# Gated depthwise-convolution block on eight cores: loads three channels ahead on SyncE's queue, product stores on ScalarE's queue

### Which function is being tuned?

```python
# x: (4, 96, 256, 256) float32
v = group_norm(x)                              # 32 groups
v = einsum('oc,bchw->bohw', w_in, v)           # 96 -> 384 channels
v = irfft2(rfft2(patches8x8(v)) * fft_filt)    # per channel, on 8x8 patches
v = dwconv3x3(v, w_dw)
x1, x2 = v[:, :192], v[:, 192:]
h = gelu(relu(dwconv3x3(x1, w_dw3))) * relu(dwconv5x5(x2, w_dw5))
out = x + einsum('oc,bchw->bohw', w_out, h)    # 192 -> 96 channels
```

### Which lines change?

The store moves, statement for statement, from SyncE's program to ScalarE's, one channel late: `store(t - 1)` stands ahead of `gelu(t)`. SyncE's loop keeps the loads (now of channel t+3) and the matrix basis.

```diff
@@ SyncE
-            def store(t):
-                sp.wait_ge(gated, t + 1)
...
-            for t in range(D_RING - 1):
+            for t in range(D_RING):
                 load(t)
             for n in range(B_RING, PIECES):
                 load_basis(n)
             for t in range(HID):
-                if t + D_RING - 1 < HID:
-                    load(t + D_RING - 1)
-                if t:
-                    store(t - 1)
-                if t and t % CHUNK == 0:
-                    for k in range(PIECES):
+                if t % CHUNK and t + D_RING < HID:
+                    load(t + D_RING)
+                if t % CHUNK == 0:
+                    for k in range(PIECES if t else 0):
                         load_basis(t // CHUNK * PIECES + k)
-            store(HID - 1)
+                    load(t + D_RING)
@@ ScalarE
+            def store(t):
+                act.wait_ge(gated, t + 1)
+
+                left = OFF * P8
+                act.dma_start(dram(scratch["g"], t * GROW, [[KEPT, left], [1, KEPT]]), gt[0:left, t % G_RING, 0:KEPT]).then_inc(g_out[t % G_RING], 16)
+                act.dma_start(dram(scratch["g"], t * GROW + left * KEPT, [[KEPT, 128 - left], [1, KEPT]]),
+                             gt[left:128, t % G_RING, NT:TILES]).then_inc(g_out[t % G_RING], 16)
+                if t % TOPS == TOPS - 1:
+                    act.wait_ge(top_gated, t // TOPS + 1)
+                    act.dma_start(dram(scratch["g"], (t - TOPS + 1) * GROW + 128 * KEPT, [[NM, NTOP], [GROW, TOPS], [1, NM]]),
+                                  gt_top).then_inc(top_out, 16)
...
             for t in range(HID):
+                if t and t % CHUNK == 0:
+                    store(t - 1)
                 if t % CHUNK == 0:
                     for k in range(1, PIECES, 2):
                         keep_piece(act, act.copy, t // CHUNK * PIECES + k)
...
+                if t % CHUNK:
+                    store(t - 1)
                 gelu(t)
+            store(HID - 1)
```

### Where does the old version spend its time?

One profiled execution on the slowest core, in us unless ns is written; L12 is line 12 of the kernel. 1 busy time (PEld: TensorE's weight loads), 2 busy tenths in 40 slices (PEclk: granted clock), 3 DMA queues, 4 the chain that ended last, 5 costly groups with the idle time before them and its releaser, 6 DMA issues. The chain is left out here.

```text
span 1538.0 us, 25929 instructions; the slowest of 8 cores (1525.5 to 1538.0 us)
## 1 busy us (share of the span) xinstructions
PE 1153.3 (75%) x7744; PEld 1040.3 (68%) x7744; DVE 628.9 (41%) x826; ACT 565.6 (37%) x778; POOL 355.1 (23%) x1094
## 2 busy tenths in 40 slices
PE   3877999698777776777776977777777777758877
PEld 3767999598766776777776977676777767712222
DVE  3676776333434444443332344434333433312222
ACT  2554666332333333333332333333333333333333
POOL 1100000002333333333330033333333333300000
PEclk8997999899888888888888998888888888888898
DMA  9965999955555555555555645555565556589998
GB/s 240 272 173 176 335 336 331 290 166 144 146 146 145 147 144 147 148 148 154 144 152 157 177 117 147 147 146 147 143 147 148 146 148 154 137 244 307 290 298 241
DMA packets 130198, 289.42 MB, mean 188 GB/s; under 512 B 26709, under 2 KB 51882, under 8 KB 130048
## 3 DMA queue, kind: packets, MB, share of 16 engines
q1 hardware_dynamic: 122896, 262.79, 62.7%
q0 software_dynamic: 3360, 11.80, 3.0%
q10 hardware_dynamic: 3808, 13.17, 2.3%
HBM read 194.70 MB, written 93.00 MB: 187 GB/s over the span
## 5 line engine op out<-in xcount | busy, mean ns | idle before, releaser
L520 PE MATMUL psC<-y_high,mat_high 128*128 128x256 f32 x1152 | 383.4, 333 | 251.4 <-DVE mat_low L605 237.8
L601 DVE TENSOR_TENSOR y_low<-d,y_high 128x1024 fp32r<-128x1024 f32 x192 | 236.7, 1233 | 535.4 <-ACT y_high L563 459.3
L520 PEld LDWEIGHTS psC<-y_high,mat_high 128*128 128x128 f32 x1152 | 259.3, 225 | 259.6 <-issue 259.5
L563 ACT CAST y_high<-d 128x1024 fp32r<-128x1024 f32 x192 | 201.0, 1047 | 583.4 <-DMA d<-y_d 558.3
L520 PE MATMUL psC<-y_high,mat_low 128*128 128x256 f32 x1152 | 363.6, 316 | 0.0
L520 PE MATMUL psC<-y_low,mat_high 128*128 128x256 f32 x1152 | 363.3, 315 | 0.0
L520 PEld LDWEIGHTS psC<-y_high,mat_low 128*128 128x128 f32 x1152 | 260.4, 226 | 0.0
L520 PEld LDWEIGHTS psC<-y_low,mat_high 128*128 128x128 f32 x1152 | 258.7, 225 | 0.0
L714 PE MATMUL psD<-g,w_out 96*96 96x512 f32 x268 | 142.5, 688 | 45.6 <-ACT g L695 39.2
L648 POOL COPY shared<-d 128x64 f32<-128x64 f32 x192 | 55.1, 287 | 496.9 <-DMA d<-y_d 455.4
L508 PE MATMUL psC<-feat,shared 112*128 112x192 f32 x768 | 130.1, 333 | 26.0 <-DMA shared<-in_basis 25.9
(11 more groups left out here) (89 smaller groups left out, 1421.0 us busy)
## 6 DMA issues: line engine op xcount, KB each, us to landing
d<-y_d SPq DMA_DIRECT2D x384, 271.8 KB, 4.3
y_d<-y SPq DMA_DIRECT2D x64, 544.0 KB, 5.7
g<-g_d SPq DMA_DIRECT2D x33, 768.0 KB, 20.0
shared<-in_basis SPq DMA_DIRECT2D x96, 224.0 KB, 2.8
g_d<-shared SPq DMA_DIRECT2D x192, 104.0 KB
y_d<-y SPq DMA_DIRECT2D x64, 272.0 KB, 5.0
xp<-in_x_patches SPq DMA_DIRECT2D x17, 768.0 KB, 12.2
xr<-in_x_tiles SPq DMA_DIRECT2D x33, 384.0 KB, 17.0
```

The costliest lines, as they stand in the source:

```text
L520: pe.matmul(out[:, j * NT:(j + NJ - 1) * NT], mat[mk][:, t // 2 % 2, start:start + 128], parts[yk][:, q % 2 * (NJ - 1) * NT:(q % 2 + 1) * ...
L563: act.copy(split(y_high, t % H_RING), own_patches(t)).then_inc(high_set, 1)
L601: v.tensor_tensor(split(y_low, t % L_RING), own_patches(t), split(y_high, t % H_RING).bitcast(F32), ALU.subtract).then_inc(low_set, 1)
```

### What were the times without the change?

| what | value |
|---|---|
| median time of 3 runs | 1534.47 us |
| profiled execution, its own time | 1539.52 us |
| span of the slowest core (core 4) | 1538.0 us |
| spans of all cores | 1525.5 to 1538.0 us |
| busy: TensorE (PE) / VectorE (DVE) / ScalarE (ACT) / GpSimd (POOL) | 1153.3 / 628.9 / 565.6 / 355.1 us |
| share of the span, same order | 75% / 41% / 37% / 23% |
| mean DMA rate over the span | 188 GB/s |
| TensorE's wait ahead of line 520 for `mat_low` | 237.8 us |
| load of `d`, 384 DMAs of 271.8 KB, issue to landing | 4.3 us |

### What was expected?

Once the gate-and-store loop opened, TensorE was to nearly bound the convolution: 3.3 us per channel, some loss to later landings included, against 4.73 us. 192 times 1.43 us is 275 us less, so 1260 us, range 1205 to 1335.

### Did it help?

The edit saved 22.0% of the run time.

The changed kernel takes 1197.61 us (median of 4 runs, 1192.81 to 1208.76) where the kernel before takes 1533.88 us beside it: ratio 0.7796, 95% interval 0.7772 to 0.782. The highest run is a slow one (one die at a granted clock of 0.90 to 0.92, the other at 0.95), and the ratio is taken from the fast runs alone. The profiled execution spans 1195.8 us on its slowest core, 1181.2 to 1195.8 us over the eight.

What follows compares the result with a forecast made beforehand.

Steps and rivals of the forecast that it cites:

- the loop through gate and store: Convolution: store 0.9 us, load 5.2 us, rounding to gate 3.3 us make 9.46 us per two channels; the change removes gate and store.
- 3.1 us for TensorE at the full clock: Convolution: TensorE's products need 3.1 us per channel at the full clock, nearly the new bound; at that pace 313 us less.
- 0.2 us for later landings: Convolution: some loss to loads landing later, in the expected 3.3 us per channel beside TensorE's 3.1 us.
- the old pace: Convolution before the change: 4.73 us per channel, from 9.46 us per two channels in the timeline.
- closing the gaps gives clock back: TensorE in the convolution: granted clock 0.86 with gaps, 0.97 where 92% busy, so it should rise once gaps close.
- the loop of a slot: Convolution after the change: load, rounding (1.05 us) and remainder (about 1.3 us) close over three channels, about 7.6 us, 2.5 each.
- ScalarE's wait for the gate in front of the Gelu: Convolution, a way to no gain: it closes a new 4.8 us loop per channel, about 1545 us; slower given 0.03 overall.
- the DMA engines' throughput: Convolution: loads and stores of a channel, 0.72 MB, need 2.6 us at 277 GB/s, a limit close to TensorE's.

### Why the time fell further than predicted

**The main cause.** Before, SyncE's program put a wait for the gate of an earlier channel, and that channel's store, in front of each load. The load of channel t+2 could start only after the gate of channel t-2, and the gate of channel t comes after the rounding of channel t+2: one loop over two channels, 9.46 us, with TensorE idle in it. The change takes gate and store out of SyncE's program. Two kernels that differ by one line show it: with the stores on ScalarE's queue and a wait for that gate put back in front of the load the kernel took 1511.82 us, without the wait 1198.0 us. So 314 us of the 336 us are that wait; the other 22 us came with the move of the store to ScalarE's queue. This step of the prediction, that the loop through gate and store sets the pace and that the change opens it, was right.

The Trainium skill says in "DMA: Bandwidth & Descriptors" (section "Anatomy of one DMA — SWDGE (gpsimd) path") that a wait on a semaphore happens on the issuing sequencer before dispatch, and (section "Issuing engines are not separate DMA queues") that starting DMAs from several engines only saves issuing time on the sequencer. This case agrees with both: the other queue by itself, with the wait kept, gave 1.7% (1511.82 us), and the wait, taken out of the issuing program, gave 314 us.

**What was wrong: the size of the new pace.** The prediction took 3.3 us per channel, 3.1 us for TensorE at the full clock and 0.2 us for later landings, and so 275 us less. The step that failed is the 3.1 us. The changed kernel runs at 2.90 us: 192 x (4.67 - 2.90) = 340 us less. The 3.1 us are the length of one stretch of the trace before (701.30 to 704.40 us), and this stretch holds 30 products, the last four of one channel and all 26 of the next. The right reading is from the start of one channel's products to the start of the next, where they follow without a gap. The trace of the kernel before had it already:

```profile
698.67 0.36 PE L520 MATMUL psC<-y_high,mat_high 128*128 128x256 f32 x1 [0.64 <-DVE mat_low L605]
...
701.44 0.37 PE L520 MATMUL psC<-y_high,mat_high 128*128 128x256 f32 x1
```

In the timeline of the changed kernel:

```profile
542.12 0.37 PE L507 MATMUL psC<-y_high,mat_high 128*128 128x256 f32 x1
...
544.89 0.37 PE L507 MATMUL psC<-y_high,mat_high 128*128 128x256 f32 x1
```

That is 2.77 us both times, and with a fourth slot for the loads the kernel reached just this pace, TensorE busy 100.00 us of 100 us, at 1184.57 us. 0.33 us too much in that one term are 63 us, as much as the whole miss of 62 us. The 0.2 us for later landings were 0.13 us (2.90 less 2.77): the median from issue to landing rose only from 4.3 to 4.5 us although the DMA share went from 0.61 to 0.93. These 0.07 us, 13 us in all, nearly cancel against the old pace, which the prediction took from one pair of channels as 4.73 us where a whole chunk gives 4.67 us.

**The clock.** That closing the gaps gives clock back was right. It went from 0.86 to between 0.98 and 1.00 in the convolution, and TensorE's busy time fell by 116 us for the same instructions. Since the predicted pace was counted at the full clock, this was in the sum, and the split is about 232 us of waits and 116 us of faster products.

**The lead.** That loads go three channels ahead was no part of the gain as the change stands: with SyncE's program two channels ahead and the stores moved the kernel took 1198.0 us. It would be a large part by itself: three ahead with the stores left on SyncE took 1260.67 us, because the old loop then closes over three channels. These two are not to be added up.

**The next limits lie close together, closer than predicted.** With a third of the products left out the changed kernel took 1203.05 us: the loop of a slot (its last reader, load, landing, rounding, remainder), predicted at 2.5 us per channel, stands near 2.9 us. With four slots as well it took 1182.5 us, held by GpSimd's copies of edge values at 2.81 us, just above TensorE's 2.77; the prediction did not name GpSimd as a limit. That is why neither fewer products nor more slots brings more than about 20 us. The loop that the prediction feared, through ScalarE's wait for the gate in front of the Gelu at 4.8 us per channel, was not seen to hold any of these kernels: none with the stores on ScalarE's queue and no wait for the gate on SyncE's ran slower than 3 us per channel.

**What stays open.** Whether the DMA engines' throughput is one more limit at this level: their share reached 0.98 at 249 to 251 GB/s with four slots. A kernel with fewer bytes was not tried.

### What carries over to other kernels?

A queue that issues both loads and stores makes every later load wait for whatever the store waits for; if that is the end of the chain the load begins, the two form a loop, and its length over the number of channels in it is the pace, however idle all engines look. Find it by following one item from gate to load to gate in the timeline, then put the wait elsewhere. The other queue by itself was worth little here (1511.82 us with the wait kept); a longer lead spread the same loop over more channels (1260.67 us) but left it closed. Before a wait is believed to end with the instruction that the profile names, look in the program whether that instruction is waited for at all. And read an engine's own pace from start to start of work that follows without a gap, not from a stretch cut around one item.

### What did the runs show of the hardware that was not expected?

TensorE's clock in the kernel before fell after a gap, and these stretches of its trace show when (length in us; busy time and count of TensorE, its weight loads, VectorE, ScalarE and GpSimd; granted clock; DMA share; GB/s):

```profile
704.40:707.80 3.40, 0.00 (x0) 0.00 (x0) 2.12 (x3) 2.11 (x4) 1.34 (x6) 1.00 0.40 95
707.80:709.20 1.40, 1.33 (x11) 1.36 (x12) 0.49 (x1) 1.04 (x2) 1.02 (x5) 1.00 0.16 40
709.20:712.50 3.30, 3.30 (x20) 3.30 (x19) 1.10 (x2) 0.00 (x0) 0.90 (x1) 0.51 0.83 207
```

The gap itself and the first 1.4 us of products run at 1.00 (2.4 GHz); then, in the middle of dense work, the clock is 0.51 (1.2 GHz) for 3.3 us. A gap was thus paid for a second time, later, by products that waited for nothing. With the gaps closed, the changed kernel's clock stayed at 0.98 to 1.00 and the same 7744 instructions kept TensorE busy for 116 us less.

Issuing a DMA takes longer at times, and why stays open. In the changed kernel a load of SyncE and a store of ScalarE were issued together, and both ended at 545.99 us; in the kernel before, a load took as long with no other issue beside it, where 1.09 us is usual:

```profile
544.25 1.74 SPq L457 DMA_DIRECT2D d<-y_d  x2
...
544.64 1.35 ACTq L563 DMA_DIRECT2D g_d<-shared  x1
```

```profile
803.35 1.73 SPq L457 DMA_DIRECT2D d<-y_d  x2
```

The store took 1.35 us to issue; the median of this store is 0.48 us, the longest 1.62 us. Issuing from two engines at once does not explain it: in the changed kernel 268 of the 382 store issues under 0.7 us overlapped a load's issue too, and with the wait for the gate put back in front of the load 42 store issues took over 0.7 us, none of them beside a load's. VectorE's remainder ran during a part of each of these 42, and of each of the 14 that long in the changed kernel, but also during 129 of the short ones.

GpSimd's small copies stretch when they start while VectorE's remainder runs. In the changed kernel:

```profile
542.05 1.23 DVE L605 TENSOR_TENSOR y_low<-d,y_high 128x1024 fp32r<-128x1024 f32 x1 [0.77 <-PE psC L515]
...
542.17 1.21 POOL L658 COPY d_top<-d 64x32 f32<-64x32 f32 x1
```

This copy takes 0.23 us at the median. GpSimd's times are rough in such a profile, but its next copy, too, starts only at 543.32. Of the 768 copies into d_top 107 took over 0.6 us, and 98 of these started with 0.25 us or more of a remainder still to run; none of the 661 shorter ones did. So it matters when a copy meets a remainder, and not how busy VectorE is: with the loads three channels ahead and the stores left on SyncE, VectorE was busy for 50% of the span and GpSimd for 351.7 us, in the changed kernel 53% and 410.5 us. In the kernel with a third of the products left out and four slots, such copies set the pace, 2.81 us per channel.
